# Scores of two 16-head cross-attentions in four 32-row tiles over four banks, in place of two units of 64-row pairs

### Which function is being tuned?

```python
NUM_HEADS, HEAD_DIM = 16, 16            # x1: 128 rows, x2: 12544 rows, 256 wide
Q = split_heads(x1 @ Wq + bq, SQ)
K = split_heads(x2 @ Wk + bk, SK)
V = split_heads(x2 @ Wv + bv, SK)
scores = jnp.einsum('bhqd,bhkd->bhqk', Q, K) / jnp.sqrt(HEAD_DIM)
attn = jax.nn.softmax(scores, axis=-1)
ctx = jnp.einsum('bhqk,bhkd->bhqd', attn, V)
return ctx @ Wo + bo
```

### Which lines change?

The scores of a tile become one piece of work instead of two units: for each half of the heads, every product is four matmuls on 32 rows each (two heads, 256 columns), one into each of banks 0 to 3. One signal, `st_full`, follows all of them, and they wait for both units' exponentials of the tile before. Heads stand in PSUM in another order (`head_at`), the top products take 32-row weights in matching order, and they go two ahead of the scores and the rest behind. The columns of the shift shrink to four blocks, so that the shift is one ring piece of four matmuls and one copy.

```diff
         if t == LAST:
-            order += [("shift", t, 0), ("shift", t, 1)]
+            order.append(("shift", t, 0))
...
-        return hf * per + m % 2 * (per // 2) + m // 4, m // 2 % 2
+        return hf * per + m % 4 * 2 + m // 8, m // 4 % 2
+
+    def head_at(pos):
+
+        v, b, u, j = pos // 8, pos // 4 % 2, pos // 2 % 2, pos % 2
+        return u * per + 2 * (2 * v + b) + j
...
+                act.wait_ge(st_full, count(i, TPC, at + 1))
                 for u in range(2):
                     src = ps[:, 2 * u:2 * u + 2, :].rearrange("p a n -> p (a n)")
-                    act.wait_ge(st_full, count(i, 2 * TPC, 2 * at + u + 1))
                     act.wait_ge(plo_pool if u else plo_ready, count(i, TPC, at + 1))
...
-                nc.vector.tensor_copy(m3row[:, st % 2, k * 512:(k + 1) * 512],
-                                      ps[:, RING0 + at % RINGS, :]).then_inc(ring_free, 1)
+                nc.vector.tensor_copy(m3row[:, st % 2], ps[:, RING0 + at % RINGS, :]).then_inc(ring_free, 1)
...
-                rows = slice(m // (per // 2) * 64, (m // (per // 2) + 1) * 64)
+                rows = slice(m // 2 * 32, (m // 2 + 1) * 32)
...
-            def scores(i, st, t, u):
+            def scores(i, st, t):
...
-                pe.wait_ge(phi_ready, count(i, 2 * TPC, 2 * at + u + 1))
+                pe.wait_ge(phi_ready, count(i, 2 * TPC, 2 * at + 2))
                 keys_of = slice(t * P, (t + 1) * P)
-                halves_of = [(r, slice(64 * r, 64 * r + 64), slice(512 * r, 512 * r + 512)) for r in range(2)]
-                for r, rows, cols in halves_of:
-                    nc.tensor.matmul(ps[:, 2 * u + r, :], onesb[rows, :], m3row[rows, b, u * 512:(u + 1) * 512],
-                                     start=True, stop=False, skip_group_check=True)
-                for kk, qq in ((khi, qh), (klo, qh), (khi, ql)):
-                    for r, rows, cols in halves_of:
-                        last = nc.tensor.matmul(ps[:, 2 * u + r, :], kk[rows, b, u, keys_of], qq[rows, u, cols],
-                                                start=False, stop=True, skip_group_check=True)
+                for u in range(2):
+                    outs = [(slice(32 * r, 32 * r + 32), slice(256 * r, 256 * r + 256),
+                             ps[:, r, u * 256:(u + 1) * 256]) for r in range(4)]
+                    for rows, cols, out in outs:
+                        nc.tensor.matmul(out, onesb[rows, :], m3row[rows, b, u * 256:(u + 1) * 256],
+                                         start=(u == 0), stop=False, skip_group_check=True)
+                    for kk, qq in ((khi, qh), (klo, qh), (khi, ql)):
+                        for rows, cols, out in outs:
+                            last = nc.tensor.matmul(out, kk[rows, b, u, keys_of], qq[rows, u, cols],
+                                                    start=False, stop=True, skip_group_check=True)
                 last.then_inc(st_full, 1)
...
-                    for u in range(2):
-                        for n in groups3[u]:
-                            top(i, st + 1, t, n)
-                        if scored:
-                            scores(i, *nxt, u)
-                    for n in groups3[2]:
+                    for n in groups3[0]:
+                        top(i, st + 1, t, n)
+                    if scored:
+                        scores(i, *nxt)
+                    for n in (*groups3[1], *groups3[2]):
                         top(i, st + 1, t, n)
```

More of the change, by code:

```diff
@@ L237, in narrow_attention @@
         negated, rest = s.sb("negated", [P, heads]), s.sb("rest", [P, heads])
-        mcols = s.sb("mcols", [P, heads // 2, P], BF16)
-        m3row = s.sb("m3row", [P, 2, heads // 2 * P], BF16)
+        mcols = s.sb("mcols", [P, heads // 4, P], BF16)
+        m3row = s.sb("m3row", [P, 2, heads // 4 * P], BF16)
         acc = s.sb("acc", [P, heads, AW])
@@ L244, in narrow_attention @@
         zeros = core.constant("zero")
-        by_rows = lambda a: a.rearrange("p (u r j) -> p u r j", u=2, r=2)
-        columns = lambda k: mcols[:].rearrange("p (u j) (r n) -> p u r j n", u=2, r=2)[:, :, :, :, k]
+        by_rows = lambda a: a.rearrange("p (u r j) -> p u r j", u=2, r=4)
+        columns = lambda k: mcols[:].rearrange("p (u j) (r n) -> p u r j n", u=2, r=4)[:, :, :, :, k]
         ps = core.psum
@@ L323, in step_max @@
                 if st > 0:
-                    pool.wait_ge(shift_in_psum, count(i, 2, 2 * st))
+                    pool.wait_ge(shift_in_psum, count(i, 1, st))
                 pool.wait_ge(max_step, at + 1)
@@ L510, in top, with rows @@
                                             ALU.max).then_inc(top_ready, 1)
-            def rows(i, st, k):
-                at = piece(st - 1, "shift", LAST, k)
-                dve.wait_ge(shift_in_psum, count(i, 2, 2 * st + k + 1))
-                nc.vector.tensor_copy(m3row[:, st % 2, k * 512:(k + 1) * 512],
-                                      ps[:, RING0 + at % RINGS, :]).then_inc(ring_free, 1)
+            def rows(i, st):
+                at = piece(st - 1, "shift", LAST, 0)
+                dve.wait_ge(shift_in_psum, count(i, 1, st + 1))
+                nc.vector.tensor_copy(m3row[:, st % 2], ps[:, RING0 + at % RINGS, :]).then_inc(ring_free, 1)
             def prob_rest(i, st, t):
@@ L551, in slots @@
                     if t == LAST and more:
-                        for k in range(2):
-                            rows(i, st + 1, k)
+                        rows(i, st + 1)
                     if t == LAST and more:
@@ L646, in shift @@
                 pe.wait_ge(columns_ready, count(i, 1, st + 1))
[L647 to L652, removed]
-            def scores(i, st, t, u):
+                out = free(i, piece(st - 1, "shift", LAST, 0))
@@ L656, in scores @@
+                for j in range(heads // 4):
+                    last = nc.tensor.matmul(out[:, j * P:(j + 1) * P], mcols[:, j], identb[:],
+                                            start=(j == 0), stop=True, skip_group_check=True)
+                last.then_inc(shift_in_psum, 1)
+            def scores(i, st, t):
                 b, at = st % 2, tile(st, t)
-                if t == 0 and u == 0:
-                    pe.wait_ge(ring_free, count(i, PER, RINGS + piece(st - 1, "shift", LAST, 1) + 1))
@@ L659, in scores @@
-                pe.wait_ge(phi_ready, count(i, 2 * TPC, 2 * at + u + 1))
+                if t == 0:
+                    pe.wait_ge(ring_free, count(i, PER, RINGS + piece(st - 1, "shift", LAST, 0) + 1))
+                pe.wait_ge(phi_ready, count(i, 2 * TPC, 2 * at + 2))
                 keys_of = slice(t * P, (t + 1) * P)
-                halves_of = [(r, slice(64 * r, 64 * r + 64), slice(512 * r, 512 * r + 512)) for r in range(2)]
-                for r, rows, cols in halves_of:
-                    nc.tensor.matmul(ps[:, 2 * u + r, :], onesb[rows, :], m3row[rows, b, u * 512:(u + 1) * 512],
-                                     start=True, stop=False, skip_group_check=True)
@@ L678, in sums @@
                     pe.wait_ge(plo_pool if u else plo_ready, count(i, TPC, at + 1 + 1))
-                    for h in range(u * per, (u + 1) * per):
-                        cols = slice(h * P, (h + 1) * P)
+                    for pos in range(u * per, (u + 1) * per):
+                        h, cols = head_at(pos), slice(pos * P, (pos + 1) * P)
                         w = AW if h + 1 < heads else dh + 1
@@ L692, in sums @@
                         for n, (to, prob, val) in enumerate(parts):
-                            last = nc.tensor.matmul(to, prob, val, start=(t == 0 and h == 0 and n == 0), stop=True,
+                            last = nc.tensor.matmul(to, prob, val, start=(t == 0 and pos == 0 and n == 0), stop=True,
                                                     skip_group_check=True)
```

### What did one profiled run look like?

One profiled execution on the slowest core, in us unless ns is written; L12 is line 12 of the kernel. 1 busy time (PEld: TensorE's weight loads), 2 busy tenths in 40 slices (PEclk: granted clock), 3 DMA queues, 4 the chain that ended last, 5 costly groups with the idle time before them and its releaser, 6 DMA issues. The chain is left out here.

```text
span 3237.3 us, 79976 instructions
## 1 busy us (share of the span) xinstructions
PE 2756.2 (85%) x32394; PEld 2149.0 (66%) x32394; DVE 2202.4 (68%) x3880; ACT 1917.4 (59%) x2968; POOL 1215.2 (38%) x1347
## 2 busy tenths in 40 slices
PE   6999999956899999975886754899999999999995
PEld 4777777744677777752435643687878787878874
DVE  6787878845778777754115756577777777777773
ACT  3777777731677777761004711576767676767772
POOL 2777777720677777750103301211111111111110
PEclk7999999976999999996787756899999999999997
DMA  2000000010000000005764520000000000000002
GB/s 112 25 14 24 24 25 24 2 48 23 24 25 24 13 24 24 13 24 210 280 243 147 160 82 23 13 13 14 13 14 13 14 13 14 13 14 13 2 2 85
DMA packets 33144, 153.19 MB, mean 47 GB/s; under 512 B 3328, under 2 KB 3584, under 8 KB 27392
## 3 DMA queue, kind: packets, MB, share of 16 engines
q1 hardware_dynamic: 30720, 141.63, 12.1%
q0 software_dynamic: 2048, 6.29, 0.6%
HBM read 147.78 MB, written 0.13 MB: 46 GB/s over the span
## 5 line engine op out<-in xcount | busy, mean ns | idle before, releaser
L1134 DVE TENSOR_TENSOR l3x_plo<-l3x_p,l3x_phi 128x512 f16<-128x512 f32 x392 | 290.7, 742 | 120.4 <-ACT l3x_phi L995 115.4
L887 POOL TENSOR_TENSOR l3x_negated<-l3x_shift,l3x_maxima 128x4 f32<-128x4 f32 x56 | 33.0, 589 | 714.6 <-DVE l3x_maxima L1120 714.6
L994 ACT ACTIVATE l3x_p<-psum,l3x_unscale 128x512 f32<-128x512 f32 x392 | 269.3, 687 | 42.1 <-PE psum L1289 38.3
L409 ACT ACTIVATE l0x_p<-psum 128x1024 f32<-128x1024 f32 x196 | 201.4, 1027 | 132.4 <-PE psum L667 99.2
L409 ACT ACTIVATE l1x_p<-psum 128x1024 f32<-128x1024 f32 x196 | 201.3, 1027 | 132.2 <-PE psum L667 99.1
L313 POOL TENSOR_TENSOR l1x_plo<-l1x_p,l1x_phi 128x1024 f16<-128x1024 f32 x98 | 221.9, 2265 | 148.1 <-ACT l1x_phi L410 148.0
L313 POOL TENSOR_TENSOR l0x_plo<-l0x_p,l0x_phi 128x1024 f16<-128x1024 f32 x98 | 221.9, 2264 | 147.9 <-ACT l0x_phi L410 147.8
L995 ACT ACTIVATE l3x_phi<-psum,l3x_unscale 128x512 f16<-128x512 f32 x392 | 267.3, 682 | 0.0
L1116 DVE TENSOR_REDUCE l3x_maxima<-psum 128x1 f32<-128x448 f32 x448 | 256.6, 614 | 0.8 <-PE psum L1263 0.7
L505 DVE TENSOR_REDUCE l1x_maxima<-psum 128x1 f32<-128x448 f32 x448 | 248.4, 618 | 12.6 <-DVE l1x_vrest L494 0.9
L505 DVE TENSOR_REDUCE l0x_maxima<-psum 128x1 f32<-128x448 f32 x448 | 248.3, 618 | 12.3 <-DVE l0x_vrest L494 7.5
(11 more groups left out here) (828 smaller groups left out, 9778.7 us busy)
## 6 DMA issues: line engine op xcount, KB each, us to landing
l1f_up<-w_up SPq DMA_DIRECT2D x32, 1024.0 KB, 11.0
l1f_down<-w_down SPq DMA_DIRECT2D x32, 512.0 KB, 9.4
l0x_ctx<-ctxT SPq DMA_DIRECT2D x14, 896.0 KB, 4.6
l1x_ctx<-ctxT SPq DMA_DIRECT2D x14, 896.0 KB, 4.7
l2x_ctx<-ctxT SPq DMA_DIRECT2D x28, 448.0 KB, 4.1
l2x_ctx<-ctx SPq DMA_DIRECT2D x28, 448.0 KB, 3.5
l3x_ctx<-ctxT SPq DMA_DIRECT2D x14, 896.0 KB, 4.7
l3f_w<-mlps SPq DMA_DIRECT2D x3, 2180.0 KB, 8.0
```

What stands on the lines that cost most here:

```text
L409: nc.scalar.activation(p32[:, u], src, ACT.Exp)
L994: nc.scalar.activation(shape(p32[:, at % 2]), src, ACT.Exp, scale=unscale[:, g:g + 1])
L1134: nc.vector.tensor_tensor(plo[:, at % 2], p32[:, at % 2], phi[:, at % 2], ALU.subtract).then_inc(plo_ready, 1)
```

### How long did it take before?

| | |
|---|---|
| time, median of 3 runs | 3206.68 us (3202.92 to 3233.73) |
| profiled execution | 3239.39 us, its span 3237.3 us |
| mean granted TensorE clock of the span | 0.912 |
| window 60 to 700 us (layer 0's cross-attention): PE, DVE, ACT, POOL busy | 573.71, 486.36, 463.93, 456.33 of 640 us |
| window 860 to 1460 us (layer 1's): PE, DVE, ACT, POOL busy | 538.60, 446.32, 436.88, 432.12 of 600 us |
| granted clock in these two windows | 0.97, 0.98 |

### Faster or slower?

Run time went up by 1.8%.

The changed kernel takes 3265.87 us (median of 4, 3255.12 to 3290.32) against 3207.15 us (median of 4): 1.0176 times the time before, 95% interval 1.0128 to 1.0223, some 59 us slower where 110 us less had been forecast. The profiled execution took 3290.32 us, its span 3288.5 us.

A forecast was written before the change was run, and what follows sets the result against it. The prediction took TensorE as busiest before, then ScalarE and VectorE near 36 us a step, coupled by short buffers, at about 41 us. Taking 3.9 us off each of 28 steps, 110 us, gave 3097 us, range 3035 to 3170.

The forecast's parts named there:

- eight groups of four abreast: Scores on TensorE: four 32-row matmuls abreast make eight groups cost about 0.9 us, 1.0 us less a tile.
- The rival that the forecast named: Scores on TensorE: four row tiles run only two abreast, scores stay at 1.88 us, giving 3285 us; no separate chance given.
- the 6.8 us a step: TensorE, step of seven tiles: faster scores cut its 41 us of work to about 34.5.
- ScalarE's loop: Exponentials of a tile: four passes, 4.1 us, plus a refill of 1.13 us, so 5.2 us a tile, 36.6 a step.
- Engines near 36 us a step: Whole step: two engines near 36 us, ScalarE 36.6 and VectorE 36, coupled by short buffers, give about 41 us.
- the gain of 3.9 us: Each step of seven tiles: 3.9 us taken off, from 44.7 us to about 41 us.
- 28 steps alike: Whole kernel: the same 3.9 us taken off each of 28 steps, 110 us in all.
- The sum: Whole kernel: 3.9 us off each of 28 steps, 110 us, for a forecast of 3097 us.

### Why was the prediction wrong?

Forecast were 3097 us and 110 us less; measured were 3265.87 us and 59 us more. The main cause of the slower time is TensorE's clock: in the stretch 100 to 550 us its mean granted level was 0.86 after the change and 0.99 before. When the changed kernel's top products alone (those whose maxima give the next chunk's shift) were put on all 128 rows, with zeros in the added ones, the clock was 0.97 there and the kernel took 3219.5 us, 46 us less than with 32-row tops. The second cause is the end of each layer, where the merged scores leave nothing to refill behind ScalarE: the last six tiles of the two layers went from 24.9 to 33.8 and 34.0 us, 18.0 us together. But most of the distance to the forecast is a gain that did not come even with the clock held. Of the 169 us, by an estimate from the steps of the profiles that takes the kernel with whole-array tops as the one with the clock held, about 98 are that missing gain, about 43 the clock in the full steps and about 25 the ends of the layers.

- *TensorE is the busiest engine, and eight groups of four abreast would take about 0.9 us a tile in place of 1.88.* Right for the scores: half the heads took 0.48 us where a unit had taken 0.94, and the four matmuls started together. The rival that the forecast named, four tiles going only two abreast, did not happen. But TensorE's time did not fall by the 6.8 us a step: in the seven tiles of a step with whole-array tops it was busy 38.4 us against 41.1 before.
- *ScalarE's loop would be four passes of 4.1 us and a refill of 1.1 us, 5.2 us a tile.* Nearly right where nothing else waits: the third tile of a chunk took 5.02 us. The passes were priced too high, as each starts about 0.9 us after the one ahead, before that has ended, and ScalarE was busy for 3.8 us of a tile; the refill was 1.20 us. The two errors partly cancel.
- *Engines near 36 us a step, coupled by short buffers, would give about 41 us a step.* This step failed: the gain of 3.9 us was mis-sized. With whole-array tops, steps in which the clock did not fall took 44.45 us, against 44.68 before: 0.2 us gained. Merging the units alone, with the old matmuls, cost 3.5 us a step (48.14 us) without any fall of the clock there, and the new matmuls, the single shift piece and the whole-array tops won 3.7 us of that back. The forecast set an engine's mean load against the step and did not price GpSimd. Its load is uneven: in the last four tiles of a chunk GpSimd was busy 25.73 of 26.50 us already before the change, and 24.96 of 25.66 us with whole-array tops. There the exponentials wait 1.1 to 1.7 us for GpSimd and VectorE to leave the one buffer of probabilities, as they did before the change (1.2 us each). In the first two tiles the scores stand behind a top that waits up to 1.56 us for VectorE to free a ring bank. Shorter scores end none of these waits. Tops of another height ahead of the scores explain little of it: with the tops ahead of the scores on 32 rows and the rest on 128, two steps at full clock took 44.24 and 44.23 us. A step with all tops on 32 rows and the clock held was not seen.
- *28 steps alike.* Wrong at the end of each layer: the last six tiles, with no next chunk to prepare, already ran at 4.15 us a tile for 3.8 us of ScalarE's work, so faster scores had little to give there. The lost refill, with a clock of 0.60 in layer 0 where it had been 1.00, took 1.5 us from each. At the 5.02 us of a tile at full clock, six would take 30.1 us; so by this estimate about 5 us of the 9 in a layer are the refill and about 4 the clock.
- *The clock of the kernel before.* The sum took 0.99 for granted without saying so. The fall cost about 1.6 us in each of 26 full steps: on the mean these were 1.5 us longer than before with 32-row tops and 0.1 us shorter with whole-array tops. The kernel with whole-array tops still takes 1.0048 times the time before; its last six tiles, where there are no tops to widen, are 16.6 us longer than before (33.4 and 33.1 us).

What made the clock fall is narrowed down by what was changed. In the full steps, merging the units with the old matmuls left it at 0.98, so there the new waits alone do not do it. Putting only the tops of the kernel before on 32 rows brought it down to 0.85, so the new scores are not needed for it. With the new scores, 64-row tops left it at 0.85 and 32-row tops issued twice at 0.88; 128-row tops brought it back. So narrow tops and short scores each went with a fall, and whole-array tops undid it; how the two divide the cost was not separated, since the kernels with 64-row tops beside 32-row scores, and the reverse, also lost time to the change of height. In the last six tiles it is otherwise: there the merge with the old matmuls was enough, with a clock of 0.67 and 0.71.

### What carries over to other kernels?

When matmuls are cut into shorter row tiles, read the granted clock in short windows as well as PE's busy share: here the share was 0.81 to 1.00 while the clock fell to half, and the value products behind went from 0.12 to 0.21 us each. Before merging two buffered units into one, look for a stretch where the consumer hardly pauses (here 3.8 us of ScalarE's work in tiles of 4.15 us): that is where the refill was worth most. Look at the load of every engine tile by tile, as a mean over a step hides a stretch in which another engine is full (here GpSimd, 25.73 of 26.50 us). Where the scores stand in one engine's order behind work that waits for another engine, a saving in the scores is not a saving in the loop.

### What did the runs show of the hardware that was not expected?

A top product on 128 rows, most of them zeros, gave a faster kernel than one on 32 rows with the same useful work: 3219.5 us against 3265.87. When the kernel before had only its tops put on 32 rows, a score of another height than the top ahead of it did not start beside it: a 64-row score came 0.40 us behind a 32-row top, where a top and a score of 64 rows had started at the same time, 502.05 us. That kernel took about 0.6 us more in each of three tiles that ran at full clock. And the clock fell with 64-row matmuls too, where the merge alone left TensorE to wait: 0.67 and 0.71 in the last six tiles of the layers, against 1.00 before.
